# A state-space layer kernel: which engine splits which half of the out weights, and when

## What was changed

In the step with c = 0, ScalarE makes the second high half of the out weights behind `yt_hi`, no longer between the next step's `decay` and `xs_hi`. GpSimd now subtracts tiles 0 and 1 (it waits for the first high half alone), and VectorE subtracts tiles 2 and 3, behind `yt_lo`; before, VectorE had tiles 0 and 1 ahead of `mix`, and GpSimd tiles 2 and 3.

```diff
 # ScalarE
                             hi_wout(half_no(b, g, h), 0)
                         if not is_last(last, s):
                             make_decay(g, s + 1)
-                        if c == 0:
-                            hi_wout(half_no(b, g, h), 1)
                         if not is_last(last, s):
                             hi_xs(g, s + 1)
...
                         nc.scalar.activation(yt_hi[:, :, :].rearrange("p t i -> p (t i)"), ps_x[:, :],
                                              ACT.Copy).then_inc(yt_hi_done, 1)
+                        if c == 0:
+                            hi_wout(half_no(b, g, h), 1)
 # GpSimd
                             if c == 0:
-                                pool.wait_ge(wout_hi_done, 2 * half_no(b, g, h))
-                                nc.gpsimd.tensor_tensor(wo_lo[:, 2:4, :], load_raw[:, 2:4, :], f(wo_hi[:, 2:4, :]),
-                                                        ALU.subtract).then_inc(wout_lo_done, 1)
+                                pool.wait_ge(wout_hi_done, 2 * half_no(b, g, h) - 1)
+                                nc.gpsimd.tensor_tensor(wo_lo[:, 0:2, :], load_raw[:, 0:2, :], f(wo_hi[:, 0:2, :]),
+                                                        ALU.subtract).then_inc(wout_lo_first, 1)
 # VectorE
-                        if c == 0:
-                            dve.wait_ge(wout_hi_done, 2 * half_no(b, g, h) - 1)
-                            nc.vector.tensor_tensor(wo_lo[:, 0:2, :], load_raw[:, 0:2, :], f(wo_hi[:, 0:2, :]),
-                                                    ALU.subtract).then_inc(wout_lo_first, 1)
                         if not is_last(last, s):
                             make_mix(g, s + 1)
...
                                                 ALU.subtract).then_inc(yt_lo_done, 1)
 
+                        if c == 0:
+                            dve.wait_ge(wout_hi_done, 2 * half_no(b, g, h))
+                            nc.vector.tensor_tensor(wo_lo[:, 2:4, :], load_raw[:, 2:4, :], f(wo_hi[:, 2:4, :]),
+                                                    ALU.subtract).then_inc(wout_lo_done, 1)
```

## The computation

```python
zxbcdt = hidden_states @ in_proj_w.T           # gate, x, B, C, dt
xBC = silu(causal_conv1d(xBC, conv_w) + conv_b)
Gm = einsum('bcihn,bcjhn->bhcij', C, B)
Y_diag = einsum('bhcij,bcjhd->bcihd', Gm * L, xs)     # L = exp(segment_sum(A dt))
Y_off = einsum('bckhn,bchdn,bhck->bckhd', C, states, exp(A_cumsum))
y = (Y_diag + Y_off + D * x) * silu(gate)
yg = y.reshape(b, l, 8, 1024)
y = yg * rsqrt(mean(yg * yg, -1) + EPS) * norm_w
return y @ out_proj_w.T
```

## The kernel as it stood

| what | value |
|---|---|
| time, median of 3 runs | 1929.45 us (1928.52 to 1935.08) |
| profiled execution: time, span | 1930.24 us, 1928.1 us |
| busy share PE, PEld, DVE, ACT, POOL | 92%, 71%, 75%, 78%, 59% |
| granted TensorE clock | 0.978 of full speed |
| chain that ended last, by engine | ACT 34%, DVE 27%, issue 22%, PE 9% |
| `wo_hi` on ACT (128 x 1024) | 64 times, median 1050 ns |
| `wo_lo` tiles 0, 1 on DVE | 32 times, 1224/1340/2041 ns (min/median/max) |
| `wo_lo` tiles 2, 3 on POOL | 32 times, 2493/2696/3430 ns |

### One profiled run, no edit

One profiled execution on the slowest core, in us unless ns is written; L12 is line 12 of the kernel. 1 busy time (PEld: TensorE's weight loads), 2 busy tenths in 40 slices (PEclk: granted clock), 3 DMA queues, 4 the chain that ended last, 5 costly groups with the idle time before them and its releaser, 6 DMA issues.

```text
span 1928.1 us, 33104 instructions
## 1 busy us (share of the span) xinstructions
PE 1780.1 (92%) x10664; PEld 1363.7 (71%) x10792; DVE 1447.4 (75%) x1945; ACT 1513.2 (78%) x2278; POOL 1134.4 (59%) x840
## 2 busy tenths in 40 slices
PE   5799999999999999998678999999999999999876
PEld 3677777777777777776556777777777777777654
DVE  5678778787778777876677787877778777877665
ACT  3888888888888888887258888888888888888851
POOL 3366666566666667565334666666656676666551
PEclk9899999999999999999789999999999999999997
DMA  3112121222212111111221211211111111211110
GB/s 137 60 51 73 67 72 39 77 66 73 67 44 82 63 66 65 51 50 46 94 79 53 79 63 49 73 71 66 53 64 67 72 67 45 93 50 66 45 55 23
DMA packets 48827, 124.15 MB, mean 64 GB/s; under 512 B 15136, under 2 KB 15648, under 8 KB 40336
## 3 DMA queue, kind: packets, MB, share of 16 engines
q1 hardware_dynamic: 48784, 123.60, 19.0%
HBM read 120.39 MB, written 2.88 MB: 64 GB/s over the span
## 4 chain that ended last, share of the span: by engine, by line
ACT 34%; DVE 27%; issue 22%; PE 9%; DMA 3%; POOL 2%; DVEq 1%; ACTq 1%; SPq 1%; POOLq 0%
DVE conv L1227 14%; ACT L832 5%; ACT L937 4%; ACT mix_hi L947 4%; ACT decay L937 4%; ACT wg_hi L803 3%; DVE mix L1354 3%; ACT y_sq L1010 2%; DMA load_raw<-w_out 2%; ACT yt_hi L1005 2%; ACT xs_hi L943 2%; PE ring L504 2%; PE ring L506 2%; PE ring L505 2%; ACT conv L822 2%
## 5 line engine op out<-in xcount | busy, mean ns | idle before, releaser
L1227 DVE SCALAR_TENSOR_TENSOR conv<-ring,par,conv 128x511 f32<-128x511 f32 (+2 forms) x480 | 355.9, 746 | 54.0 <-ACT conv L822 42.5
L1132 POOL TENSOR_TENSOR y<-y_sum,gate 128x512 f32<-128x512 f32 x128 | 167.8, 1311 | 305.1 <-DVE y_sum L1384 281.5
L1072 POOL TENSOR_TENSOR tile_lo<-tile_raw,tile_hi 128x512 fp32r<-128x512 f32 x162 | 235.2, 1461 | 178.0 <-ACT tile_hi L795 178.0
L1354 DVE SCALAR_TENSOR_TENSOR mix<-decay,gram 128x1024 f32<-128x1024 f32 x128 | 232.1, 1813 | 77.2 <-ACT decay L937 75.9
L504 PE MATMUL ring<-xn_hi,tile_hi 128*128 128x512 f32 x648 | 274.3, 423 | 14.8 <-POOL tile_lo L1072 10.9
L1360 DVE TENSOR_TENSOR mix_lo<-mix,mix_hi 128x1024 bf16<-128x1024 f32 x128 | 197.5, 1543 | 85.7 <-ACT mix_hi L947 85.5
L506 PE MATMUL ring<-xn_hi,tile_lo 128*128 128x512 f32 x648 | 255.9, 395 | 0.0
L505 PE MATMUL ring<-xn_lo,tile_hi 128*128 128x512 f32 x648 | 254.8, 393 | 0.0
L504 PE MATMUL ring<-wo_hi,yt_hi 128*128 128x512 f32 x512 | 215.1, 420 | 26.1 <-DVE yt_lo L1412 26.0
L504 PE MATMUL ring<-wg_hi,xn_hi 128*128 128x512 f32 x536 | 221.5, 413 | 5.4 <-POOL wg_lo L1080 3.6
L828 ACT ACTIVATE x_cm<-conv 128x512 f32<-128x512 f32 x128 | 80.8, 631 | 174.2 <-DVE conv L1227 172.8
(11 more groups left out here) (180 smaller groups left out, 4509.6 us busy)
## 6 DMA issues: line engine op xcount, KB each, us to landing
tile_raw<-w_xbc SPq DMA_DIRECT2D x160, 256.0 KB, 2.6
load_raw<-w_gate SPq DMA_DIRECT2D x32, 1024.0 KB, 4.9
load_raw<-w_out SPq DMA_DIRECT2D x32, 1024.0 KB, 4.9
part<-x_in SPq DMA_DIRECT2D x2, 1024.0 KB, 5.9
rows_rhs<-cum_rows SPq DMA_DIRECT2D x128, 6.0 KB
rows_lhs<-cum_rows SPq DMA_DIRECT2D x128, 6.0 KB
load_raw<-w_base SPq DMA_DIRECT2D x2, 1024.0 KB, 4.8
x_cm<-x_in SPq DMA_DIRECT2D x2, 1024.0 KB, 5.3
```

The source lines that it names most:

```text
L1072: nc.gpsimd.tensor_tensor(tile_lo[:, slot, :], tile_raw[:, slot, :], f(tile_hi[:, slot, :]), ALU.subtract).then_inc(tile_lo_done, 1)
L1132: nc.gpsimd.tensor_tensor(y[:, :], y_sum[:, :], gate[:, s % 2, :], ALU.mult).then_inc(y_done, 1)
L1227: ins = nc.vector.scalar_tensor_tensor(out=total[:, d:SEQ], in0=ring[:, bank, 0:SEQ - d], scalar=par[:, o + 3 - d:o + 4 - d], in1=total[:, ...
L1354: nc.vector.scalar_tensor_tensor(out=mix[:, :, :], in0=decay[:, :, :], scalar=1.0, in1=gram[:, c:c + 1, :].to_broadcast([P, HALF_HEADS, P] ...
```

## On the chip

New time over old: 1.0053, so slower.

The changed kernel took 1941.1 us (median of 7 runs, 1934.14 to 1945.73), the kernel before 1929.45 us (7 runs, 1927.01 to 1935.08): a ratio of 1.0053, 95% interval 1.0039 to 1.0066. (Ratios here come from all the runs of a pair; they aren't the quotient of the two medians, which is 1.0060.) It is slower by half a per cent, and its runs scatter more. The profiled execution took 1937.14 us; it is one of the faster runs.

A forecast was written before the change was run, and what follows sets the result against it. TensorE was taken as close to full in both kinds of step, its 26.0 us wait for yt_lo capping the direct win. 16 x (0.4 - 0.3) = 1.6 us saved gave 1927 us, 8 in 10 between 1915 and 1938.

The forecast's parts named there:

- mix can start about 1.4 us earlier: First step of a group: VectorE's mix starts about 1.4 us earlier, lasting 2.5 to 3.4 us; yt_lo comes about 1.5 us earlier.
- the gain of 0.4 us in the first step of a group: Out product starts at 410.2 to 411 instead of 410.72, mix_hi and mix_lo 0.3 to 0.9 us earlier; 0.4 us taken.
- VectorE's split was put at 1.2 to 2 us: First step of a group: VectorE's split of the out weights needs 1.2 to 2 us more, ending the product's wait.
- ScalarE's second high half was put at 6.4 to 7.4 us after y_sum: First step of a group: ScalarE makes the second half of the out weights from about 407.9 to 408.95.
- In the fifth step the product was to start 0.3 us later: Fifth step: yt_hi moves 1.05 us up, VectorE's split ends at 355.8, so the out product starts about 0.3 us later.
- The sum of 1.6 us saved: Whole kernel: 16 x (0.4 - 0.3) = 1.6 us over both kinds of step, both terms uncertain by half a microsecond.
- The other side, as forecast: Both kinds of step: VectorE's split takes 2 us, 0.8 us lost in each of 32 steps, 1953 us; slower 0.13.

## Afterwards

### Why the prediction was wrong

The forecast was 1927 us, range 1915 to 1938, most likely no difference; measured were 1941.1 us, 0.53% slower.

**The main cause.** In the first step of a group GpSimd's split now starts 2.2 us earlier and so runs where VectorE has two small copies of parameters to make. They stall behind it (the first takes 1.76 us instead of 0.17), in some groups the second stalls behind GpSimd's next operation as well (1.07 us), and `mix`, `yt_lo` and VectorE's split, which the out product waits for, come late. Where the second copy is late too, in three of fourteen groups of the traced execution, TensorE's pause before that product grows from 0.97 to 2.26 us. In nine others it grows to 1.28 us only. In the two that open a sequence it grows from 0.65 to 1.88 us for another reason: the copies are no slower there than before, and the product waits for VectorE's split, which now stands behind `yt_lo` and takes 1.96 us. In three of the five groups with a long pause TensorE's clock then drops to half for 3.4 us, which makes a group 1.9 to 2.3 us longer than its like with the clock kept. With GpSimd's split held back until the copies are made, the kernel took 1931.72 us, 1.0003 times the kernel before, instead of 1.0053 times; with TensorE kept busy in the pause and the copies left stalled, 1.0020 times; with both, 0.9987 times.

**Step that failed first: "mix can start about 1.4 us earlier".** It was worked out from the split that no longer stood in front of mix. Two copies of 0.17 us between `xs` and mix were not in the sum, and nothing was asked of what VectorE does in the 2.2 us by which GpSimd's split moved up. Mix started 0.3 us later than before in ordinary first steps, those of the nine groups without a long pause (5.25 instead of 4.95 us after y_sum, the step's start) and 1.2 us later where the second copy stalled too. The forecast had let mix be slowed by GpSimd and not the operations ahead of mix. With the copies kept clear of GpSimd's split, mix does start 1.3 us earlier than before (3.66 us).

**Second step: the gain of 0.4 us in the first step of a group.** The forecast put the out product at 410.2 to 411 against 410.72 before and called that a gain of nothing to 0.5 us; its own later end is a loss of 0.3 us. Counted from the step's y_sum, that is 8.7 to 9.5 us against 9.2, and the ordinary product came at 9.50 us. Even with the copies clear it came at 9.42, because VectorE's split waits for ScalarE's second high half.

**Terms that were missing: TensorE's clock, and the groups that open a sequence.** The forecast priced a later product at its lateness, half a microsecond here or there. The traces put 6.5 us of the loss on the clock and 3.5 us on lateness alone, with 2.2 us saved in the other groups. And it took all sixteen first steps to be like the one that it read; the two that open a sequence cost about 3 of these 10 us.

**Sized about right.** VectorE's split was put at 1.2 to 2 us and takes 1.58 us. ScalarE's second high half was put at 6.4 to 7.4 us after y_sum and comes there. In the fifth step the product was to start 0.3 us later and starts 0.54 us later; that step's pause is 0.3 us, the clock holds, and the steps around it give the time back. The sum of 1.6 us saved is near what ordinary groups save (2.2 us in nine), but by luck: the product of their first step is 0.3 us late, not early, and the groups are 0.25 us shorter because `y_off` and the convolution behind it come 0.2 us earlier.

**The other side, as forecast, was the wrong one.** It had VectorE's split meeting GpSimd's `xd` and `xs_lo` and losing 0.8 us in each of 32 steps, 1953 us. The split does last between 1.25 and 1.97 us, but in the traced execution the loss is rare and large and sits in five groups, not in all.

**ScalarE's part of the change is good.** With the second high half back between `decay` and `xs_hi` and the rest as changed, the kernel took 1955.26 us, 1.0116 times the kernel before.

**What stays open.** Why the second copy stalls in one group and not in the next isn't known beyond the 10 ns or so between its start and that of GpSimd's operation: of sixteen groups it was 3 in one execution and 8 in another. And the same pause of 1.9 or 2.26 us is followed by the low clock in some steps and not in others; this was counted, not explained. That the copies carry the loss, and not something else that GpSimd's early split does, is shown by the traces and only in part by a time: with the copies made a step earlier no first step has a pause of 2.26 us, but the kernel took 1.0031 times the kernel before. The remainder was read from the trace (three falls of the clock and 0.3 us a group for the new place) and not tested by itself. In three traces of variants of the change (not in those of the two kernels compared) one group is about 2 us longer because ScalarE waits 2.3 to 3.6 us for a load of weights in its fourth step; whether the change has a part in that isn't known. And the extra matmuls weren't tried in the kernel before, where no first step has a low clock that they could save.

### What to carry to other kernels

When work moves to an earlier time on GpSimd, look at every VectorE operation in the stretch that it moves into, the tiny ones too: a copy of 50 columns that landed under a GpSimd operation took as long as that operation had left to run, and everything behind it on VectorE shifted. Price a longer pause of TensorE by what its clock does afterwards as well as by its length, by looking in the trace for pauses of that length. And judge a change of half a per cent group by group: here nine groups were faster and five slower, by up to 3 us, and only the length of each showed that most steps gained and what spoiled it.

### What the runs showed of the hardware

VectorE's small copies of parameters didn't run beside a GpSimd operation that had started 0.1 us or more before them: they ended 0.05 us after that operation (0.89 and 1.76 us instead of 0.17). Where the two started within 0.02 us of each other, it went either way: the copy took 0.17 us, or it waited and took 1.07 us. The Trainium skill (SBUF — State Buffer, SBUF: two separate sides) says that the two engines share a pair of ports as an exclusive lock, held for a whole instruction; the trace agrees. It goes both ways: when mix (1.23 us) started 0.04 us ahead of it, GpSimd's split, 2.38 us at its shortest in the changed kernel, took 3.45 us.

TensorE's clock fell to half in 10 of 18 first steps with a pause of 1.87 to 2.27 us ahead of the out product, counted over the changed kernel and the runs with GpSimd's split held back, with ScalarE's part undone and with the copies made earlier; behind a pause of 1.31 us or less ahead of that product it never fell in any run. (In the kernel before with the copies moved it fell in two first steps, behind a pause of 2.6 us that comes earlier in the step.) Four extra matmuls of 1.17 us together in that pause kept it at full rate in every first step of both traces that had them.
